# Attention weights folded later, behind the spread of the third maximum

## The diff under test

The sixteen folding products leave their place behind the first attention; 14 fill products stand there. They now follow `spread_max(3)`, which spreads the fourth of the five maxima, `amax[:, 3]`; counted from the tokens' own, number 0, it is the third. They begin when ScalarE has read all up tiles, because they are written into four of those tiles' banks or free ones (3, 4, 6, 5). The fill behind that spread goes from 22 products to 7, and it and the last stage's fill go to bank 7 and wait until VectorE has read that stage's maximum. ScalarE takes `A` out after the signs and `Bh` after the table load behind them; TensorE waits for all four copies ahead of the attention's queries.

```diff
--- before.py
+++ after.py
@@ -170,7 +170,7 @@
 
         NT = 2 * FC0
         TILE_BANKS = (3, 1, 6, 2, 4, 5, 0)
-        AB_BANKS = (4, 5, 2, 3)
+        AB_BANKS = (3, 4, 6, 5)
         WFT_BANKS = (0, 1, 4)
         XQ_BANKS = (6, 5)
         NSQ_BANKS = (1, 2, 4)
@@ -183,8 +183,8 @@
         Y_BANKS = (5, 6)
 
 
-        WARM = {"first loads": 18, "second layer norm": (4, 4), "token integers": 7, "up scale": 6,
-                "quantisation": {2: 24, 3: 22, 4: 6}, "attention layer norm": 8,
+        WARM = {"first loads": 18, "folded weights": 14, "second layer norm": (4, 4), "token integers": 7, "up scale": 6,
+                "quantisation": {2: 24, 3: 7, 4: 6}, "attention layer norm": 8,
                 "row of maxima": 1, "expert layer norm": 10}
 
         def hi_by_vector(u, t):
@@ -379,20 +379,23 @@
             pe.wait_ge(norm_ready, 2)
             dot_products(1)
 
-            pe.wait_ge(ld["watt"], 16)
             pe.wait_ge(norm_ready, 3)
-            for f in range(2):
-                for j in range(HH):
-                    w = watt[:, f * HH + j, :]
-                    i = mm(ps[:, AB_BANKS[f], j * C:(j + 1) * C], w[:, 0:D], w[:, D:D + C], start=True, stop=True)
-                i.then_inc(AB_ps, 1)
-            pe.wait_ge(cos_ready, 2)
-            for f in range(2):
-                for j in range(HH):
-                    w = watt[:, f * HH + j, :]
-                    i = mm(ps[0:C, AB_BANKS[2 + f], j * D:(j + 1) * D], w[:, D + C:D + 2 * C], w[:, D + 2 * C:2 * D + 2 * C],
-                           start=True, stop=True)
-                i.then_inc(AB_ps, 1)
+            keep_clock_up(5, WARM["folded weights"])
+
+            def fold_weights():
+                pe.wait_ge(ld["watt"], 16)
+                pe.wait_ge(uq_ready, FC0)
+                for f in range(2):
+                    for j in range(HH):
+                        w = watt[:, f * HH + j, :]
+                        i = mm(ps[:, AB_BANKS[f], j * C:(j + 1) * C], w[:, 0:D], w[:, D:D + C], start=True, stop=True)
+                    i.then_inc(AB_ps, 1)
+                for f in range(2):
+                    for j in range(HH):
+                        w = watt[:, f * HH + j, :]
+                        i = mm(ps[0:C, AB_BANKS[2 + f], j * D:(j + 1) * D], w[:, D + C:D + 2 * C], w[:, D + 2 * C:2 * D + 2 * C],
+                               start=True, stop=True)
+                    i.then_inc(AB_ps, 1)
 
             def turn_weights(w):
                 pe.wait_ge(wq_ready, w + 1)
@@ -414,7 +417,6 @@
 
             for h in range(2):
                 if h == 1:
-                    pe.wait_ge(AB_ready, 2)
                     turn_weights(2)
                 keep_clock_up(7, WARM["second layer norm"][h])
                 pe.wait_ge(xn2_ready, h + 1)
@@ -425,12 +427,11 @@
                 i.then_inc(xT_ps, 1)
             pe.wait_ge(ident_q_ready, 1)
             spread_max(0)
-            pe.wait_ge(AB_ready, 4)
+            pe.wait_ge(cos_ready, 2)
             keep_clock_up(3, WARM["token integers"])
 
             pe.wait_ge(wfT_ready, 3)
             pe.wait_ge(wfT_lo_ready, 1)
-            pe.wait_ge(AB_ready, 4)
             for j in range(2 * NT):
                 if j == NT:
                     pe.wait_ge(wfT_lo_ready, 2)
@@ -451,18 +452,26 @@
             pe.wait_ge(raw_ready, NT)
             for k in range(2, 5):
                 spread_max(k)
-                keep_clock_up(TILE_BANKS[NT - 1], WARM["quantisation"][k])
+                if k == 3:
+                    fold_weights()
+                if k == 2:
+                    keep_clock_up(TILE_BANKS[NT - 1], WARM["quantisation"][k])
+                else:
+                    pe.wait_ge(gmax_read, k + 1)
+                    keep_clock_up(7, WARM["quantisation"][k])
 
             for c in range(FC0):
                 pe.wait_ge(o_ready, FC0 + c + 1)
                 i = mm(ps[:, 0, 0:D], o_own[:, c, :], wdT[:, c, :], start=(c == 0), stop=(c == FC0 - 1))
             i.then_inc(down_ps, 1)
-            keep_clock_up(TILE_BANKS[NT - 1], WARM["attention layer norm"])
+            keep_clock_up(7, WARM["attention layer norm"])
 
 
             pe.wait_ge(xn_ready, NB + 1)
             tr(ps[:, 7, 0:P], xn[:, 0, :], ident[:, :]).then_inc(x3T_ps, 1)
             pe.wait_ge(x3T_ready, 1)
+
+            pe.wait_ge(AB_ready, 4)
 
             def queries(k):
                 bank, first, n = Q_PARTS[k]
@@ -698,12 +707,7 @@
             act.wait_ge(ld["ctxT"], 16)
             af(ctxT_hi[0:C, :], ctxT[:, :], ACT.Copy).then_inc(ctxT_hi_ready, 1)
             deviations(0)
-            for f in range(2):
-                act.wait_ge(AB_ps, f + 1)
-                af(A[:, f * HH:(f + 1) * HH, :].rearrange("p h c -> p (h c)"), ps[:, AB_BANKS[f], 0:HH * C], ACT.Copy
-                   ).then_inc(AB_ready, 1)
             deviations(1)
-            take_values(0)
 
             def take_weights(w):
                 act.wait_ge(wfT_ps, w + 1)
@@ -714,7 +718,6 @@
                 i = af(xn[:, b, :], xs[:, b, :], ACT.Identity, scale=rstd[:, b:b + 1], bias=nmr[:, b:b + 1])
             i.then_inc(xn2_act, 1)
             take_weights(0)
-            take_values(1)
             take_weights(1)
             take_weights(2)
 
@@ -769,7 +772,13 @@
                 af(pq[:, c, :], act3[:, c, :], ACT.Copy, scale=qs[:, 3, 1:2]).then_inc(pq_act, 1)
             af(sgn[:, :, :], g_raw[:, :, 0:P], ACT.Sign).then_inc(sgn_g_ready, 1)
             af(sgn_u[:, :, :], ps[:, 0:3, 0:P], ACT.Sign).then_inc(u_own_ready, 1)
+            for f in range(2):
+                act.wait_ge(AB_ps, f + 1)
+                af(A[:, f * HH:(f + 1) * HH, :].rearrange("p h c -> p (h c)"), ps[:, AB_BANKS[f], 0:HH * C], ACT.Copy
+                   ).then_inc(AB_ready, 1)
             nc.scalar.preload_act_table(ACT.Sqrt)
+            take_values(0)
+            take_values(1)
 
             def own_deviation(k):
                 act.wait_ge(var_ready, 5 + k)
```

## The program it belongs to

```python
x = x + _L0_xattn_ref(_layernorm(x), ctx_768, Wv, bv, Wt, bt)     # cosine similarities
x = x + _L0_ffn_ref(_layernorm(x), w_gate, w_up, w_down)
x = x + _L1_xattn_ref(_layernorm(x), ctx_768, Wq, Wk, Wv, Wout, bout)   # 8 heads of 128
x = x + _L1_ffn_ref(_layernorm(x), gate_w, gate_b, w1, b1, w2, b2)      # 8 experts, the best 2
...
# _L0_ffn_ref
def act_qdq(x):
    scale = jnp.maximum(jnp.max(jnp.abs(x)) / qmax, 1e-12)
    return jnp.clip(jnp.round(x / scale), -qmax - 1.0, qmax) * scale
x = act_qdq(x)
up = act_qdq(x @ lpbq_dequant(w_up).T)
gate = act_qdq(x @ lpbq_dequant(w_gate).T)
sig = fixed_qdq_u16(jax.nn.sigmoid(gate))
gate = act_qdq(gate * sig)
o = act_qdq(gate * up)
return o @ lpbq_dequant(w_down).T
...
# _L1_xattn_ref, per head: sim = (x Wq)(ctx Wk)^T = x A ctx^T;  out = attn (ctx Wv) Wout = attn ctx B
```

## Baseline

| what | before |
|---|---|
| time, median of 3 runs | 113.31 us (113.0 to 114.51) |
| the profiled execution: its time / span of its slowest core | 113.39 us / 111.6 us |
| spans of the 8 cores | 110.3 to 111.6 us |
| busy: TensorE matmul / VectorE / ScalarE / GpSimd | 92% / 74% / 61% / 18% |
| fill products (L311), 220 records | 29.4 us |
| chain that ended last, by engine | PE 50%, DVE 26%, DMA 6%, ACT 6% |
| granted clock of TensorE | 0.999 to 1.0 on all cores |

### Profiler output for the unedited kernel

How to read it: one execution, slowest core, us unless ns; L and a number is a source line. 1 busy time by engine, 2 the same in 40 slices (tenths; PEclk the granted TensorE clock), 3 DMA queues, 4 the chain that set the end, 5 groups by cost and what they waited for, 6 DMA issues and landing times.

```text
span 111.6 us, 1880 instructions; the slowest of 8 cores (110.3 to 111.6 us)
## 1 busy us (share of the span) xinstructions
PE 102.2 (92%) x678; PEld 87.6 (79%) x678; DVE 82.2 (74%) x233; ACT 68.6 (61%) x138; POOL 20.0 (18%) x34
## 2 busy tenths in 40 slices
PE   5997999979899999897979899999999997999990
PEld 5993769878688898896867667677777795999990
DVE  5849787898999999899609939958766775483341
ACT  5004789485986999990055479694462925775740
POOL 7033008900397400000015300000000000200000
PEclk9999999999999999999999999999999999999999
DMA  2999999999810000000000000000000000000000
GB/s 77 172 258 330 303 308 335 317 320 336 283 56 6 3 0 0 0 0 6 0 0 3 0 0 0 0 0 6 0 0 0 0 0 0 0 0 6 0 0 24
DMA packets 1704, 8.78 MB, mean 79 GB/s; under 512 B 192, under 2 KB 576, under 8 KB 1312
## 3 DMA queue, kind: packets, MB, share of 16 engines
q1 hardware_dynamic: 1552, 8.61, 25.7%
q10 hardware_dynamic: 144, 0.07, 0.3%
HBM read 8.61 MB, written 0.07 MB: 78 GB/s over the span
## 4 chain that ended last, share of the span: by engine, by line
PE 50%; DVE 26%; DMA 6%; ACT 6%; issue 5%; POOL 3%; SPq 1%; DVEq 0%; ACTq 0%
PE ps L612 7%; PE ps L620 6%; DMA ctxT<-ctxT_dram 6%; DVE max_cols L1113 4%; DVE act L1036 3%; PE ps L519 3%; PE ps L520 3%; PE ps L521 3%; DVE amax L1014 3%; PE ps L528 3%; POOL xs L270 3%; PE ps L530 2%; PE ps L529 2%; PE ps L442 2%; PE ps L446 2%
## 5 line engine op out<-in xcount | busy, mean ns | idle before, releaser
L311 PE MATMUL ps<-ones 128*128 128x128 f32 x220 | 29.4, 294 | 1.3 <-POOL minus_half L242 1.3
L311 PEld LDWEIGHTS ps<-ones 128*128 128x128 f32 x220 | 28.5, 210 | 1.4 <-POOL minus_half L242 1.3
L818 ACT ACTIVATE E<-ps 128x512 f32<-128x512 f32 x16 | 9.7, 605 | 7.4 <-PE ps L521 6.7
L1122 DVE TENSOR_TENSOR P_lo<-E,P_hi 128x512 fp32r<-128x512 f32 x16 | 10.9, 689 | 4.1 <-ACT P_hi L820 3.9
L834 ACT ACTIVATE hid<-ps,small 128x128 f32<-128x128 f32 x32 | 9.1, 367 | 4.5 <-PE ps L612 4.5
L1113 DVE TENSOR_REDUCE max_cols<-ps 128x1 fp32r<-128x1024 f32 x8 | 9.4, 1216 | 2.8 <-PE ps L485 2.8
L612 PE MATMUL ps<-x4T,w 128*128 128x128 f32 x64 | 8.6, 278 | 0.4 <-DVE x4T L1172 0.4
L620 PE MATMUL ps<-w,hid 128*128 128x128 f32 x64 | 8.3, 275 | 0.0
L612 PEld LDWEIGHTS ps<-x4T,w 128*128 128x128 f32 x64 | 7.8, 192 | 0.6 <-DVE x4T L1172 0.6
L1014 DVE TENSOR_REDUCE amax<-ps 128x1 f32<-128x512 f32 x12 | 7.9, 686 | 0.0
L620 PEld LDWEIGHTS ps<-w,hid 128*128 128x128 f32 x64 | 7.7, 192 | 0.0
(11 more groups left out here) (211 smaller groups left out, 217.9 us busy)
## 6 DMA issues: line engine op xcount, KB each, us to landing
w<-w_dram SPq DMA_DIRECT2D x2, 2048.0 KB, 23.1
watt<-watt_dram SPq DMA_DIRECT2D x1, 1792.0 KB, 13.6
wf<-wf_dram SPq DMA_DIRECT2D x1, 576.0 KB, 8.1
xs<-x_dram SPq DMA_DIRECT2D x2, 256.0 KB, 4.6
b<-b_dram SPq DMA_DIRECT2D x1, 512.0 KB, 26.6
ctxT<-ctxT_dram SPq DMA_DIRECT2D x1, 384.0 KB, 7.0
ctx<-ctx_dram SPq DMA_DIRECT2D x1, 384.0 KB, 14.3
small<-small_dram SPq DMA_DIRECT2D x1, 88.0 KB, 14.3
```

Of the source, the lines that this page charges most:

```text
L311: mm(ps[:, bank, 0:P], ones[:, :], ones[:, :], start=True, stop=True)
L818: i = af(E[:, t, :], o, ACT.Exp, scale=SM_SCALE)
L1122: v.tensor_tensor(P_lo[:, t, :], E[:, t, :], P_hi[:, t, :].bitcast(fp32), ALU.subtract).then_inc(lo_dve, 1)
```

## A guess before measuring

It took TensorE's late fill and the down product to be on the path to everything behind: 113.31 + 0.55, about 113.85 us. It predicted 113.8 us, range 113.2 to 114.5 us, with 0.94 for within 2%.

## On the chip

The kernel now needs 0.62% more time.

| what | before | after |
|---|---|---|
| time, median of 20 runs each | 113.77 us (113.0 to 116.37) | 114.38 us (113.58 to 121.64) |
| ratio after / before | | 1.0062, 95% interval 1.0034 to 1.0090 |
| profiled execution: time / span of its slowest core | 113.39 / 111.6 us | 113.68 / 111.9 us |
| spans of the 8 cores | 110.3 to 111.6 us | 111.3 to 111.9 us |

The kernel became slower by 0.62%, some 0.70 us (0.0062 x 113.5 us).

A forecast was written before the change was run, and what follows sets the result against it.

The forecast's parts named there:

- the sum: Whole kernel: 113.31 us plus 0.55 us for the down product's later end, about 113.85 us.
- The early place gives nothing back: Behind the first attention: TensorE still idles for VectorE's normalised tokens at 23.53 us, so 28 fill records instead return nothing.
- Products and fill push the fifth spread past its slack: Late place: products end at 49.85 us, spread's result moves 0.58 us, 0.25 is slack, VectorE's read slips by 0.35 us.
- The last fill delays the down product: Fill waits for the read and ends at 53.65 us; down product, before at 52.88 us, ends some 0.55 us later.
- ScalarE's copies are free: Ahead of the attention's layer norm: ScalarE's four moved copies fit its idle time.
- The clock stays up: TensorE waiting for ScalarE around 46 us: no row shows its clock falling from 2.4 to 1.2 GHz.
- a remote way to 119 us: Clock falls around 46 us, doubling products and fill of 5.4 us; chance 0.04 for slower by over 2%.

## Afterwards

### Why the prediction was right, and where it was off

The prediction said 113.8 us, within 113.2 to 114.5 and slower by some 0.55 us; the median was 114.38 us, slower by some 0.70 us. The direction and the place were right, and one of its steps missed. That the sizes are close is in part luck: the path costs 0.40 us, less than the 0.55 us forecast, and executions with a lowered clock, which the sum left out, add to the measured ratio. The median stands near the upper bound because before itself took 113.77 us in this comparison and not the 113.31 us that the sum began with.

The main cause of the slower time is that TensorE's two fills in the products' new place, behind the spreads of the fourth and the fifth maximum, came to lie ahead of products on the path, which costs 0.40 us on every core. The larger part is a wait: the six fill products behind the fifth maximum's spread wait until VectorE has read it, and the down product stands behind them. Without that wait the stretch from the fourth spread to the attention's transposition took 11.00 instead of 11.26 us; that wait alone in the kernel before made 11.11 of 10.86 us; without it and with 3 instead of 7 fill products behind the folding products the stretch was 10.86 us again at full clock, though the products stayed late.

- **The early place gives nothing back.** Right. TensorE waited 0.60 us for VectorE's tokens both times, and from the first text product to the fourth spread it took 36.21 to 36.27 us before and 36.22 to 36.31 us after.
- **Products and fill push the fifth spread past its slack.** Right in mechanism, too large in size: the read was to slip by 0.35 us (its own numbers give 0.33), from 51.63 to 51.98, and came at 51.77; cutting the fill gave back 0.15 us. The products were priced at 2 x 1.90 us from the first half's spacing in their early place, and took 3.58 us from their start to the fill behind them. They began at 46.20 us, 0.14 us behind the end of ScalarE's last read, a gap that the sum put at nothing. The fill took 1.57 us instead of 1.62, and the spread, right behind other products, left a record of 0.39 instead of 0.49 us.
- **The last fill delays the down product.** Right in mechanism; the start came close because two errors nearly cancel. It was forecast at 53.65 us and was 53.56: the read was 0.21 us earlier than forecast, but the fill began 0.06 us behind the read's end and took 1.44 instead of 1.38 us. The down product ran in 0.83 instead of 1.11 us, and its end, with the path behind it, was late by 0.40 us, not 0.55; the forecast's 0.55 takes 0.89 us for it, which no row gave. The Trainium skill, "PSUM — Partial Sum Buffer", in "Engine vs sequencer instructions", says that TensorE's products start and complete in program order; the trace agrees, with the operand ready at 52.98 us and the product behind the last fill at 53.56.
- **ScalarE's copies are free.** Right: 3.25 us of idle time were left behind them.
- **The clock stays up.** This step missed. A fall around 46 us was given as a remote way to 119 us. In 8 of 19 executions of the change one or two cores had a mean granted clock of about 0.985. The one core that was traced with such a clock, in the kernel without the last fill's wait and with the shorter fill, ran at half clock for part of the products only: it took 5.25 instead of 3.58 us for them and 0.91 us more for the stretch. The measured ratio rests on 17 executions of the change, with a median of 114.17 us, and on 14 of before, with one of 113.51. The 6 of the 17 with a lowered core have a median of 114.84 us, the other 11 one of 113.87: 0.36 us over before, the size of the path's 0.40. So what the path leaves of the 0.70 us comes from those six. That this is a loss through the change is not shown: the clocks of before are not on record in this comparison, and its six executions of 114.87 us and more are not among the 14. Later, on one chip, a lowered core was met in 10 of 20 executions with the products late behind idle time, against 3 of 26 of before; so the late place brings it more often, at a price that stays open. With three fill products in that idle time it was met in 1 of 12, and the kernel was 0.41% slower, close to the path alone; but this was on another chip, where before had such a core in 1 of 22, and the interval of its ratio overlaps with the change's own.

### What to carry to other kernels

A product that keeps the clock up needs a free bank as much as a real one: in a bank that someone still reads it brings a wait into TensorE's order, and what is behind it on the path waits too, here 0.25 us. When real work takes the place of fill, look at the wait in front of that work; with 0.68 us of idling there some core showed a lowered clock in 18 of 39 executions, and with three fill products in it in 1 of 12, though on another chip. Where eight cores start at different times, compare two kernels from mark to mark inside the trace: 0.14 and 0.25 us could be told apart to 0.02 us there, while the ratios of the times had intervals worth 0.4 to 0.9 us. And ask which executions a ratio rests on before its last 0.3 us are explained.

### What the runs showed of the hardware that was not expected

Half clock on one core came after idle stretches of only 0.57 and 0.68 us with work around them, and not in every execution: in the same execution, of the kernel without the last fill's wait and with the shorter fill, another core idled 0.58 and 0.67 us in the same place and stayed at 1.00. A wait of some 0.60 us ahead of fill products in that place lowered no single core in 10 executions, on another chip. And the same 16 products ran in 3.58 us in the late place, against 3.73 us in the early one (from 17.16 to 20.89, where the turning of the weights follows).
